# A table of both edge ends, five window gathers instead of ten, and a new order of the setup products

**Profile.** The page is one execution under the profiler, slowest core; times in us unless marked ns, Lnnn a source line. Parts: engine busy times, 40 slices in busy tenths (PEclk is TensorE's granted clock), DMA queues, the critical chain, the costliest instruction groups (busy, mean ns, idle before and its releaser), DMA issues.

```text
span 675.0 us, 18421 instructions
## 1 busy us (share of the span) xinstructions
PE 601.9 (89%) x5196; PEld 545.0 (81%) x5196; DVE 600.1 (89%) x3045; ACT 439.6 (65%) x1267; POOL 464.2 (69%) x481
## 2 busy tenths in 40 slices
PE   5167699999999999999999999999999999999850
PEld 2056699999999988899898999898999899897740
DVE  4466459999999989999999999999999999999992
ACT  0012114877877777777777777777778778778581
POOL 0777777777777777777777777777777777776001
PEclk9559779999999999999999999999999999999695
DMA  3264334667667666666676676675766666664122
GB/s 98 49 148 80 73 55 100 152 146 169 148 152 162 145 143 157 149 149 152 153 158 146 152 158 152 142 159 138 161 155 160 143 149 156 157 141 90 35 70 52
DMA packets 200064, 88.66 MB, mean 131 GB/s; under 512 B 79844, under 2 KB 192568, under 8 KB 199961
## 3 DMA queue, kind: packets, MB, share of 16 engines
q1 hardware_dynamic: 184920, 72.07, 43.7%
q0 software_dynamic: 15040, 15.40, 14.0%
HBM read 61.51 MB, written 25.91 MB: 130 GB/s over the span
## 4 chain that ended last, share of the span: by engine, by line
POOL 40%; PE 27%; issue 14%; DVE 12%; DMA 3%; ACT 1%; POOLq 0%; SPq 0%; DVEq 0%
POOL v_sb L587 39%; PE bank L826 5%; PE bank L772 5%; PE bank L830 4%; PE bank L777 4%; PE bank L811 3%; DMA v_sb<-in_x,src_now 3%; DVE hot L1229 3%; DVE stats L1262 2%; PE bank L815 2%; PE bank L823 2%; DVE r_sb L1245 1%; DVE y L1272 1%; ACT out_sb L687 1%; PE bank L746 1%
## 5 line engine op out<-in xcount | busy, mean ns | idle before, releaser
L587 POOL DMA_INDIRECT v_sb<-in_x,src_now x448 | 441.8, 986 | 136.6 <-issue 131.7
L687 ACT ACTIVATE out_sb<-r_sb,shift,rstd 112x64 f32<-112x64 f32 x880 | 302.5, 429 | 1.8 <-DVE shift L1221 1.8
L664 ACT COPY vt_sb<-bank 96x512 f32<-96x512 f32 x112 | 65.1, 581 | 206.4 <-PE bank L815 203.3
L826 PE MATMUL bank<-node_w,xt_sb 128*112 128x128 f32 x896 | 184.1, 288 | 0.0
L830 PE MATMUL bank<-y,hot 128*112 128x128 f32 x896 | 174.5, 277 | 6.1 <-DVE hot L1229 6.0
L826 PEld LDWEIGHTS bank<-node_w,xt_sb 128*112 128x112 f32 x896 | 129.0, 180 | 25.9 <-issue 25.9
L1262 DVE BATCH_NORM_STATS2 stats<-r_sb 112x6 f32<-112x64 f32 x896 | 145.4, 204 | 1.0
L830 PEld LDWEIGHTS bank<-y,hot 128*112 128x112 f32 x896 | 130.8, 180 | 7.1 <-DVE hot L1229 7.1
L772 PE MATMUL bank<-edge_w,vt_sb 96*128 96x128 f32 x896 | 123.0, 281 | 10.1 <-ACT xt_sb L666 8.0
L1229 DVE TENSOR_SCALAR hot<-order,pair_col,alpha 128x112 f32<-128x112 f32 x448 | 122.8, 342 | 0.3
L772 PEld LDWEIGHTS bank<-edge_w,vt_sb 96*128 96x128 f32 x896 | 112.2, 197 | 13.1 <-ACT xt_sb L666 12.1
(11 more groups left out here) (246 smaller groups left out, 498.4 us busy)
## 6 DMA issues: line engine op xcount, KB each, us to landing
x_sb<-in_x SPq DMA_DIRECT2D x111, 224.0 KB, 4.1
out<-out_sb SPq DMA_DIRECT2D x111, 224.0 KB
pair_b<-pair_scratch SPq DMA_DIRECT2D x112, 112.0 KB
v_sb<-in_edge_attr SPq DMA_DIRECT2D x448, 16.0 KB
v_sb<-in_x,src_now POOLq DMA_INDIRECT x448
dst_rows_i<-in_dst SPq DMA_DIRECT2D x1, 195.3 KB
local_scratch<-local SPq DMA_DIRECT2D x1, 120.0 KB, 2.1
pair_scratch<-pair SPq DMA_DIRECT2D x1, 120.0 KB, 2.4
```

The lines of the kernel that those rows point to most:

```text
L587: pool.indirect_dma_start(out=v_sb[:, j % VRING, w, 0:F], out_offset=None, in_=x, in_offset=bass.IndirectOffsetOnAxis(ap=src_now[:, j // 6 ...
L687: last = nc.scalar.activation(out_sb[:, slot, b, :], r_sb[:, m % RRING, b, :], ACT.Identity, bias=shift[:, (j - 13) % 4, b:b + 1], scale=r ...
L826: nc.tensor.matmul(h[0:PW, at:at + 2 * F], xt_sb[:, (j - 9) % RING, w, :], node_w[:], start=False, stop=False)
```

**Old kernel.**

- median of 3 runs: 677.22 us (676.38 to 678.41)
- profiled execution: own time, span: 676.57 us, 675.0 us
- mean granted TensorE clock: 0.941
- busy: PE, DVE, ACT, POOL: 601.9, 600.1, 439.6, 464.2 us
- chain that ended last, by engine: POOL 40%, PE 27%, issue 14%, DVE 12%
- gathers of x (L587): number, mean busy: 448, 986 ns
- first one begins, last one ends: 30.58 us, 608.68 us
- TensorE's transposes of a quad's v_sb (L811) begin at: 37.26, 45.12, 51.57, 56.04, 60.17, 64.53, 69.57, 75.11 us
- the same, 27 quads apart: 95.42 and 230.84 us

**Task.**

```python
h_src = x[src]; h_dst = x[dst]
e = h_src @ attn_w[0, :64] + h_dst @ attn_w[0, 64:] + attn_b[0]
e = where(e >= 0, e, 0.2 * e)
m = h_src @ proj_w[:, :64].T + efeats @ proj_w[:, 64:].T
e_exp = exp(e - segment_max(e, dst)[dst])
alpha = e_exp / segment_sum(e_exp, dst)[dst]
z = segment_sum(alpha[:, None] * m, dst)
h = relu(concatenate([x, z], axis=1) @ apply_w.T + apply_b)
out = layernorm(x + h)
```

**Change tried.** ScalarE's queue loads the sources, ScalarE interleaves sources and destinations in one tile, and stores it in DRAM as one table. Five indirect transfers fetch both ends of the windows from it, each 1 KB per row instead of 512 B; the index is doubled. The first of them has its own semaphore; its sources alone are transposed and give src_now. On TensorE the count products come first, those with above_last in bf16, and the weights' transposes and the product with proj_sb come after them. VectorE's copies of these move behind the start table. pair_i gets a tile of its own.

```diff
@@ -42,6 +42,7 @@
 
 def gnn_kernel(nc, x, src, dst, ef, proj_w, attn_w, attn_b, apply_w, apply_b, out):
     pair_scratch = nc.dram_tensor("pair_scratch", (NWP, P), BF16, kind="Internal").ap()
+    ends_scratch = nc.dram_tensor("ends_scratch", (2 * N_EDGES,), I32, kind="Internal").ap()
     local_scratch = nc.dram_tensor("local_scratch", (NWP, P), BF16, kind="Internal").ap()
 
     ctx = ExitStack()
@@ -163,23 +164,25 @@
             return early.enter_context(nc.sbuf_tensor(name, shape, dt))
 
         dst_rows_i = sb_early("dst_rows_i", [RQ, RE], I32)
+        src_rows_i = sb_early("src_rows_i", [RQ, RE], I32)
+        ends_i = sb_early("ends_i", [RQ, RE, 2], I32)
         dst_rows = sb_early("dst_rows", [RQ, RE])
         prev_i = sb_early("prev_i", [RQ, 1], I32)
         prev_f = sb_early("prev_f", [RQ, 1])
-        above_last = sb_early("above_last", [RQ, NWP])
+        above_last = sb_early("above_last", [RQ, NWP], BF16)
+        ones_col16 = sb_early("ones_col16", [RQ, 1], BF16)
         holds = sb_early("holds", [RQ, NWP])
         below = sb_early("below", [WC, RE])
         count_in_row = sb_early("count_in_row", [WC, 5])
         first_edge = sb_early("first_edge", [WC, 5])
         start_f = sb_early("start_f", [WC, 5])
         start_i = sb_early("start_i", [WC, 5], I32)
-        win_dst_i = sb_early("win_dst_i", [WC, 5, P], I32)
-        win_src_i = sb_early("win_src_i", [WC, 5, P], I32)
+        win_i = sb_early("win_i", [WC, 5, P, 2], I32)
         win_src = sb_early("win_src", [WC, 5, P])
         win_dst = win_src
         local = sb_early("local", [WC, 5, P])
         local16 = sb_early("local16", [WC, 5, P], BF16)
-        pair_i = win_dst_i
+        pair_i = sb_early("pair_i", [WC, 5, P], I32)
         pair16 = sb_early("pair16", [WC, 5, P], BF16)
         batch_local = sb_early("batch_local", [16, NSB, P], BF16)
         like_last = sb_early("like_last", [WC, 5, P])
...
...
@@ -566,14 +573,11 @@
             pool.wait_ge(s_ident, 1)
             nc.gpsimd.iota(iota_i[:], pattern=[[NPB, NWP]], base=0, channel_multiplier=0).then_inc(s_iota, 1)
             pool.wait_ge(s_starts, 1)
+            pool.wait_ge(s_ends_out, 16)
             for c in range(5):
-                pool.indirect_dma_start(out=win_src_i[:, c, :], out_offset=None, in_=src.unsqueeze(0),
+                pool.indirect_dma_start(out=win_i[:, c, :, :].rearrange("p e h -> p (e h)"), out_offset=None, in_=ends_scratch.unsqueeze(0),
                                         in_offset=bass.IndirectOffsetOnAxis(ap=start_i[:, c:c + 1], axis=1)
-                                        ).then_inc(s_wsrc, 16)
-            for c in range(5):
-                pool.indirect_dma_start(out=win_dst_i[:, c, :], out_offset=None, in_=dst.unsqueeze(0),
-                                        in_offset=bass.IndirectOffsetOnAxis(ap=start_i[:, c:c + 1], axis=1)
-                                        ).then_inc(s_wdst, 16)
+                                        ).then_inc(s_win_first if c == 0 else s_win_rest, 16)
 
 
             def step(q, j, i):
@@ -654,7 +658,15 @@
         @block.scalar
         def _(act):
 
+            act.dma_start(src_rows_i[:], src.rearrange("(q e) -> q e", e=RE)).then_inc(s_ends_in, 16)
             nc.scalar.preload_act_table_set("natural_log_exp_and_others")
+            act.wait_ge(s_ends_in, 16)
+            nc.scalar.copy(ends_i[:, :, 0], src_rows_i[:])
+            act.wait_ge(s_weights[0], 16)
+            nc.scalar.copy(ends_i[:, :, 1], dst_rows_i[:]).then_inc(s_ends, 1)
+            act.wait_ge(s_ends, 1)
+            act.dma_start(ends_scratch.rearrange("(q e) -> q e", e=2 * RE),
+                          ends_i[:].rearrange("q e h -> q (e h)")).then_inc(s_ends_out, 16)
 
             def step(q, j, i):
                 m = q - 13
@@ -729,26 +741,29 @@
 
         @block.tensor
         def _(pe):
+            pe.wait_ge(s_above, 1)
+            for c in range(5):
+                nc.tensor.matmul(bank[2][0:WC, c:c + 1], above_last[:, c * WC:(c + 1) * WC], ones_col16[:],
+                                 start=True, stop=True)
+            pe.wait_ge(s_holds, 1)
+            for c in range(5):
+                nc.tensor.matmul(bank[3 + c][0:WC, 0:RE], holds[:, c * WC:(c + 1) * WC], dst_rows[:],
+                                 start=True, stop=True).then_inc(s_rows, 1)
             pe.wait_ge(s_ident, 2)
             pe.wait_ge(s_weights[4], 16)
             nc.tensor.transpose(bank[0][0:F, 0:F], a2_sb[:], ident[0:F, 0:F])
             pe.wait_ge(s_weights[5], 16)
             pe.wait_ge(s_weights[6], 16)
             nc.tensor.transpose(bank[0][:, 64:128], a1_twice[:], ident[0:F, 0:F]).then_inc(s_wt, 1)
+            pe.wait_ge(s_first_diag, 1)
+            nc.tensor.matmul(across_ps, across_ones, first_diag, start=True, stop=True).then_inc(s_first_row, 1)
             pe.wait_ge(s_a2t, 1)
             pe.wait_ge(s_weights[3], 16)
             nc.tensor.matmul(bank[1][0:FV, 0:F], proj_sb[:], a2_t[:], start=True, stop=True).then_inc(s_ew, 1)
-            pe.wait_ge(s_holds, 1)
-            for c in range(5):
-                nc.tensor.matmul(bank[2][0:WC, c:c + 1], above_last[:, c * WC:(c + 1) * WC], ones_col[0:RQ, :],
-                                 start=True, stop=True)
-            for c in range(5):
-                nc.tensor.matmul(bank[3 + c][0:WC, 0:RE], holds[:, c * WC:(c + 1) * WC], dst_rows[:],
-                                 start=True, stop=True).then_inc(s_rows, 1)
-            pe.wait_ge(s_first_diag, 1)
-            nc.tensor.matmul(across_ps, across_ones, first_diag, start=True, stop=True).then_inc(s_first_row, 1)
             pe.wait_ge(s_srcf, 1)
-            for c in range(4):
+            nc.tensor.transpose(bank[1][:, 0:WC], win_src[:, 0, :], ident[0:WC, 0:WC]).then_inc(s_src_t, 1)
+            pe.wait_ge(s_srcf, 2)
+            for c in range(1, 4):
                 nc.tensor.transpose(bank[1][:, c * WC:(c + 1) * WC], win_src[:, c, :], ident[0:WC, 0:WC])
             nc.tensor.transpose(bank[3][:, 0:WC], win_src[:, 4, :], ident[0:WC, 0:WC]).then_inc(s_src_t, 1)
             pe.wait_ge(s_local, 1)
@@ -920,6 +935,7 @@
             nc.vector.memset(edge_w[:], 0.0)
             nc.vector.memset(attn_dst[:], 0.0).then_inc(s_pad, 1)
             nc.vector.memset(ones_col[:], 1.0)
+            nc.vector.memset(ones_col16[:], 1.0)
             dve.wait_ge(s_iota, 1)
             nc.vector.tensor_copy(ident[:], iota_i[:, 0:P]).then_inc(s_ident, 1)
             dve.wait_ge(s_ident, 1)
@@ -936,7 +952,8 @@
             nc.vector.tensor_copy(dst_rows[:], dst_rows_i[:])
             done(nc.vector.tensor_copy(prev_f[:], prev_i[:]))
 
-            nc.vector.tensor_scalar(above_last[:], starts[0:RQ, :], dst_rows[:, RE - 1:RE], None, ALU.is_gt)
+            nc.vector.tensor_scalar(above_last[:], starts[0:RQ, :], dst_rows[:, RE - 1:RE], None, ALU.is_gt
+                                    ).then_inc(s_above, 1)
             done(nc.vector.tensor_scalar(holds[:], starts[0:RQ, :], prev_f[:], None, ALU.is_gt))
             nc.vector.tensor_tensor(holds[:], holds[:], above_last[:], ALU.subtract).then_inc(s_holds, 1)
             nc.vector.memset(ones3[:], 1.0)
@@ -944,11 +961,6 @@
             nc.vector.memset(same[:, :, 0:1], 0.0)
             nc.vector.memset(same[:, :, P:P + 1], 0.0)
             done(nc.vector.memset(node_w[:], 0.0))
-            dve.wait_ge(s_wt, 1)
-            nc.vector.tensor_copy(a2_t[:], bank[0][0:F, 0:F]).then_inc(s_a2t, 1)
-            nc.vector.tensor_copy(node_w[0:F, 0:F], bank[0][0:F, 64:128])
-            nc.vector.tensor_copy(node_w[F:P, F:2 * F], bank[0][F:P, 64:128])
-
             for c in range(5):
                 dve.wait_ge(s_rows, c + 1)
                 done(nc.vector.tensor_scalar(below[:], bank[3 + c][0:WC, 0:RE], base[0:WC, c:c + 1], None, ALU.is_lt,
@@ -958,21 +970,30 @@
 
             done(nc.vector.tensor_scalar(first_edge[:], first_edge[:], float(N_EDGES), None, ALU.min))
             done(nc.vector.tensor_scalar(start_f[:], first_edge[:], float(N_EDGES - P), None, ALU.min))
-            nc.vector.tensor_copy(start_i[:], start_f[:]).then_inc(s_starts, 1)
+            nc.vector.tensor_scalar(start_i[:], start_f[:], 2.0, None, ALU.mult).then_inc(s_starts, 1)
             nc.vector.memset(across_ones, 1.0)
             for c in range(5):
                 last = nc.vector.tensor_scalar(first_diag[:, c * WC:(c + 1) * WC], ident[0:WC, 0:WC],
                                                first_edge[:, c:c + 1], None, ALU.mult)
             last.then_inc(s_first_diag, 1)
-
-            dve.wait_ge(s_ew, 1)
-            dve.wait_ge(s_weights[7], 16)
-            nc.vector.tensor_copy(edge_w[:, 0:F], bank[1][0:FV, 0:F])
-
+            dve.wait_ge(s_wt, 1)
+            nc.vector.tensor_copy(a2_t[:], bank[0][0:F, 0:F]).then_inc(s_a2t, 1)
+            nc.vector.tensor_copy(node_w[0:F, 0:F], bank[0][0:F, 64:128])
```

(29 more changed lines are left out.)

**Predicted.** GpSimd's unbroken stream of 448 gathers of x was taken to bound the kernel, so its start counts: 677.2 - 8.3 = 668.9 us, taken as 669.2 us, 8 in 10 between 666.5 and 672.8.

**After the run.** The kernel now needs 1.2% less time.

The changed kernel took 668.2 us (median of 4 runs, 667.05 to 669.4), the kernel before 676.85 us beside it. The ratio is 0.9881 with a 95% interval of 0.9855 to 0.9906: 8.1 us less (6.4 to 9.8), worked out as 0.0119 x 676.85.

A forecast was written before the change was run, and what follows sets the result against it.

The forecast's parts named there:

- Five window gathers instead of ten: GpSimd's setup: the ten window gathers, 18.16 to 30.58 us, become five, 6.2 us less.
- The sources of the first gathers: Setup ahead of the gathers of x: their sources ready by 21.5 us, before the first gather at 22.3 us.
- The start table: TensorE's count products in setup: start near 7.6 instead of 10.47 us; about 2.1 of these 2.9 us reach the table.
- The table's landing: Setup store to DRAM: the interleaved table written by 11 us, well before its first reader at 16 us.
- TensorE's lag: TensorE's start moves only about 5.3 us; it lags gathers 3 us more, buffers absorb that, caught up by about quad seven.
- The way to no gain: TensorE, nearly full, stays longer at half clock and never catches up: 9 us cost, about 678 us; no separate chance given.
- the milder rival: Milder form of TensorE falling behind: only the 5.3 us of its start are kept, 672 us; no separate chance given.
- start term: GpSimd's first gather of x at 22.3 us, 8.3 us earlier, from the start table and fewer window gathers.

**Why the prediction was right.**

**What set the time.** The forecast was 669.2 us; the kernel took 668.2 us, 8.1 us less than before (ratio 0.9881, interval 0.9855 to 0.9906). The main cause is that GpSimd begins its 448 back-to-back gathers of x earlier, at 23.65 instead of 30.58 us. From there on nothing holds the stream: the longest idle time before any gather of x is 0.3 us, the issue gap, in both kernels, and what follows the last gather takes 66.3 us in both. Two runs on one chip show the cause, where the kernel before took 674.46 us. With five unused gathers put ahead of those of x, the stream began at 29.12 us and the ratio to before was 0.9985; with VectorE's setup made longer instead, the stream began at 23.41 us and the ratio was 0.9882. TensorE's first transposes came at 37.4 us in both, as late as before the change (37.26 us). So 5.7 us of stream start made about 7 us (5 to 9), and TensorE's earlier start made nothing that could be measured. By its two parts, the new order of the products alone gained 2.0 us, and the table with its five gathers alone 4.2 us.

**Five window gathers instead of ten: right.** Forecast 6.2 us, measured 6.13 us (12.42 to 6.29 us from the first window gather to the first of x). A window row of 1 KB costs GpSimd no more than one of 512 B: 0.92 us each.

**The sources of the first gathers: right.** The prediction wanted them by 21.5 us and they were there at 21.95, ahead of GpSimd at 23.65 us, since the first of the five feeds them alone.

**The start table: the term that was mis-sized.** The prediction said that the count products would begin 2.9 us earlier, that a longer stretch at the slower pace would take back 0.8, and that 2.1 us would reach start_i; 0.80 us did. It took VectorE's first step as unchanged, at the old time, and so put the new load of the sources at nothing. It is this load that moved the step: the transfer, issued at 0.99 us ahead of the others, made the destinations land 1.3 us later (first cast at 6.81 instead of 5.52 us). These 1.3 us are the whole of the miss: the fp32 products began 1.59 us earlier instead of 2.9, and took 0.79 us longer than before, as allowed. With the load issued behind that of the destinations the cast was back at 5.24 us. The new order alone, without the load, brought start_i forward by 3.88 us, to 13.82: there the products took 4.98 us, against 6.62 us in the changed kernel's profile. That the 0.8 us came out so well is in part luck: the products change from one per 1.33 us to one per 0.68 us at a moment that differs between executions of the same setup (5.77, 6.54 and 6.62 us for the ten instructions, start_i at 15.96, 16.65 and 16.90 us in three profiles). The page "DMA: Bandwidth & Descriptors" of the Trainium skill says under "Issuing engines are not separate DMA queues" that transfers from different engines run on the same 16 DMA engines and interleave; the trace agrees, with the 1.3 us.

**The table's landing: wrong, without harm.** It was to be written by 11 us. In the changed kernel the store's queue moved its last packet between 14.5 and 14.75 us. In two other kernels, where the store came last, its reader began 1.0 to 1.4 us after the last packet, so here it could have begun at 15.5 to 16.1 us (an estimate), against 17.36 us when start_i let it go. Some 1.3 to 1.9 us of margin is all there is: with the sources loaded only behind the destinations, the store was issued at 10.42 us, among the loads of x, the first window gather had to wait for it until 18.42 us, and the gain over the kernel before was only 4.0 us. With the sources' load issued as the third on SP's queue and start_i at 14.33 us, the store, issued at 7.92 us, was again the last to come, and the ratio stayed at 0.9881.

**TensorE's lag: right, and smaller than feared.** It was to start 5.3 us earlier (4.59 measured) and to catch up by the seventh quad; its fourth already waited for gathers, at 47.66 us. The way to no gain, a TensorE that never catches up, did not occur; with VectorE's setup made longer, TensorE started 4.8 us later still, and it cost nothing (ratio 0.9882). With that run the milder rival falls too, by which only TensorE's own 5.3 us would be gained (672 us).

**Why the total fits although its start term missed.** 8.3 us were forecast for the start, 6.93 measured. The profiled stream was 1.18 us shorter than before, and the two misses cancel. That part is luck, not insight: over eight kernels the stream took 576.6 to 581.1 us, and the difference lies in how long single gathers last (mean busy 0.983 to 0.993 us), with the same 0.3 us between them. The measured gain, 6.4 to 9.8 us by its interval, can't tell 6.9 from 8.3 us.

**What stays open.** The order alone gained 2.0 us (interval 0.6 to 3.5) from a start 3.88 us earlier, and the kernel with the sources' load held back 4.0 us (2.5 to 5.5) from 5.86 us; so in these two an earlier start did not pay us for us. Their profiled streams were 1.2 and 3.0 us longer than that of the kernel before, whose only profile is of a rather slow execution (676.57 us, against a median of 674.46 on the chip of these two), and both profiles are among the slowest executions of their kernels.

What lengthens single gathers was not isolated by a run, but the traces show beside what they are long. In each of the eight profiles the longest gather of all, 2.5 to 3.2 us, starts during the same VectorE instruction, a TENSOR_TENSOR of 2.0 us somewhere between 44 and 55 us, and ends only after it; at the usual 0.94 us it would have ended before VectorE's next instruction. The changed kernel's:

```profile
44.33 2.02 DVE L1197 TENSOR_TENSOR links<-batch_local 16x3556 bf16<-16x3556 bf16 x1
44.52 3.10 POOL L591 DMA_INDIRECT v_sb<-in_x,src_now  x1 [0.30 <-issue]
46.39 1.11 DVE L1199 TENSOR_SCALAR links<-links 16x3612 bf16<-16x3612 bf16 x1
```

Later on, 19 of the 42 gathers of over 1.05 us in the changed kernel overlap one of two short VectorE instructions that come once in two quads (L1225 and L1229), and only 34 of the other 406; in the other seven profiles it is 32 to 42% against 8 to 9%. So the length of the stream goes with how VectorE's work falls against the gathers. That it causes it, and that it made the gains of those two kernels small, is not shown. The page "DMA: Bandwidth & Descriptors" of the Trainium skill says under "SWDGE vs HWDGE vs iDMA" that GpSimd writes its descriptors to a part of SBUF from which VectorE's two-port mode can lock it out; no run here shows whether that is what the longer gathers are.

**What to carry to other kernels.**

Where one engine issues a long stream with a constant gap and nothing between, ask when the stream begins, and treat the setup as a race to that moment. VectorE and TensorE, busy for 97 and 99% of the middle of this kernel, did not set its time, with six quads of buffers between. Each us of the start need not come back in full: of 3.9 and 5.9 us, two of the kernels here gave back 2.0 and 4.0. Halving the number of indirect transfers by fetching wider rows paid in full here, since their cost was per transfer. An early transfer added "for free" in the setup can delay those that the critical chain waits for, here by 1.3 us, and a store through DRAM needs its own place in the sum: here, among other loads, 8 to 9 us until its reader could start. No run here shows what it takes alone.

**What the runs showed of the hardware.**

- An indirect transfer of 96 rows took GpSimd 0.92 us with 512 B and with 1 KB in each row; it landed 2.4 to 2.5 us after issue (median) with the first, 2.6 to 2.8 us with the second.
- A 391 KB store from SBUF to DRAM, issued among 1.3 MB of loads, let its reader go 8.0 us after it was issued at 10.42 us (the sources loaded behind the destinations) and 9.0 us after it was issued at 7.92 us (the sources' load third on SP's queue).
- The count products came at two paces, one per 1.33 us at first and one per 0.68 us later, and the moment of the step moved between executions with the same instructions: the ten product instructions took 5.77 and 6.62 us in two profiles of the same setup (with the spare gathers, and the changed kernel). The granted clock is recorded as 1.00 (2.4 GHz) from 0 to 16 us in all of them, so the record does not show this step, and that the clock made it, as the prediction had it ("half clock"), is an inference from the factor of two. The page "TensorE: Matmul & The Clock Gate" of the Trainium skill says under "What's actually happening" that an idle array starts at 1.2 GHz and that activity releases it to 2.4 GHz; no record here shows it for this stretch. Both levels are on record soon after: the granted clock is 0.50 from 20 to 30 us in the kernel before and in the changed one, where TensorE is busy for 1.9 and 1.8 us, and 1.00 from 300 to 600 us, where it is busy for nearly all of it.
- A gather of x lasted 0.94 us at its shortest; 6 to 13 per kernel lasted 1.4 to 3.2 us, the longest always within the first 60 us, beside VectorE's instruction of 2.0 us.
